# Split-precision products in a fused AdaLN, attention and expert kernel: the terms of the rounded part ahead of the term of the remainder

### What is the reference?

```python
h = x_cond @ W.T + b + 2.0 * (x_cond @ A[slot]) @ Bm[slot]   # per batch
q, k, v = h @ Wq, h @ Wk, h @ Wv        # 32 query heads, 8 groups of keys/values, D = 128
q, k = rope(q), rope(k)
probs = softmax(where(causal, q @ k.T * D**-0.5, -inf))
x = x + (probs @ v) @ Wo + bo           # 64 items: 8 groups x 8 batches, 4 heads each
h = polyval(coeffs[::-1], x)            # degree 7
gate = softmax([h, text/vision ratio] @ gate_w + gate_b); top 2 of 3 by the first token
x = x + sum_i share_i * (act_i(h @ w1_i + b1_i) @ w2_i + b2_i)   # tanh, gelu or silu
```

### What does the change do?

In `output` and `values` all matmuls whose operand is the rounded part come first and wait only for that part; the wait for the remainder stands behind them, and then come the matmuls with the remainder. `down` (the second products of the experts) is split in the same way, and its four weight slices with a run-time address are formed in both loops. `up` keeps its order of matmuls; only the helper is written out. The number of matmuls and their shapes stay as they were. The counts of `s_last_heads` now stand in the second loop.

```diff
@@ -1441,20 +1441,25 @@
             def output(m):
 
                 g = m // 4
-                pe.wait_ge(s_oT_lo, m + 1)
+                pe.wait_ge(s_oT_hi, m + 1)
                 pe.wait_ge(s_lo, CHUNK["O", 2 * LOADED[m // 8] + g % 2, 3] + 1)
                 if m > 0:
                     pe.wait_ge(s_acc, m)
                 for r in range(REP):
-                    ins = three(bank(Y_BANK), [(oT_hi[:, r * P:(r + 1) * P], oT_lo[:, r * P:(r + 1) * P],
-                                                *weights(12 + g % 2 * REP + r, 0, C))], first=r == 0, last=r == REP - 1)
+                    w_hi, w_lo = weights(12 + g % 2 * REP + r, 0, C)
+                    pe.matmul(bank(Y_BANK), oT_hi[:, r * P:(r + 1) * P], w_hi, start=r == 0, stop=False)
+                    pe.matmul(bank(Y_BANK), oT_hi[:, r * P:(r + 1) * P], w_lo, start=False, stop=False)
+                pe.wait_ge(s_oT_lo, m + 1)
+                for r in range(REP):
+                    w_hi, _ = weights(12 + g % 2 * REP + r, 0, C)
+                    ins = pe.matmul(bank(Y_BANK), oT_lo[:, r * P:(r + 1) * P], w_hi, start=False, stop=r == REP - 1)
                     if m == ITEMS - 1 and r < REP - 1:
                         ins.then_inc(s_last_heads, 1)
                 ins.then_inc(s_Y, 1)
 
             def values(m):
 
-                pe.wait_ge(s_pT_lo, m + 1)
+                pe.wait_ge(s_pT_hi, m + 1)
                 if m == 0:
                     pe.wait_ge(s_hT, 8)
                     pe.wait_ge(s_zero, 1)
@@ -1462,7 +1467,10 @@
                 if m > 0:
                     pe.wait_ge(s_oT_lo, m)
                 v = v_at(m % 4, group(m) % 2)
-                three(bank(PV_BANK), [(V_hi[:, v], V_lo[:, v], pT_hi[:], pT_lo[:])]).then_inc(s_PV, 1)
+                pe.matmul(bank(PV_BANK), V_hi[:, v], pT_hi[:], start=True, stop=False)
+                pe.matmul(bank(PV_BANK), V_lo[:, v], pT_hi[:], start=False, stop=False)
+                pe.wait_ge(s_pT_lo, m + 1)
+                pe.matmul(bank(PV_BANK), V_hi[:, v], pT_lo[:], start=False, stop=True).then_inc(s_PV, 1)
 
             def gate_products(half):
 
@@ -1502,15 +1510,9 @@
             experts = {}
 
 
-            def moving(to, pairs, slot, e):
-
-                for k, (s_h, s_l) in enumerate(pairs):
-                    at = e * (KT * C) + (slot + k) * C
-                    w_hi, w_lo = W_hi[:, bass.ds(at, C)], W_lo[:, bass.ds(at, C)]
-                    pe.matmul(to, s_h, w_hi, start=(k == 0), stop=False)
-                    pe.matmul(to, s_l, w_hi, start=False, stop=False)
-                    ins = pe.matmul(to, s_h, w_lo, start=False, stop=(k == KT - 1))
-                return ins
+            def expert_weights(slot, e):
+                at = e * (KT * C) + slot * C
+                return W_hi[:, bass.ds(at, C)], W_lo[:, bass.ds(at, C)]
 
             def up(u):
 
@@ -1523,7 +1525,13 @@
                 if u > 1:
                     pe.wait_ge(s_pre, u - 1)
                 at = lambda k: slice(k * B * P + r * P, k * B * P + (r + 1) * P)
-                moving(bank(u % 2), [(hT_hi[:, at(k)], hT_lo[:, at(k)]) for k in range(KT)], 0, experts[u]).then_inc(s_up, 1)
+                to = bank(u % 2)
+                for k in range(KT):
+                    w_hi, w_lo = expert_weights(k, experts[u])
+                    pe.matmul(to, hT_hi[:, at(k)], w_hi, start=k == 0, stop=False)
+                    pe.matmul(to, hT_lo[:, at(k)], w_hi, start=False, stop=False)
+                    ins = pe.matmul(to, hT_hi[:, at(k)], w_lo, start=False, stop=k == KT - 1)
+                ins.then_inc(s_up, 1)
 
             def turn(u):
 
@@ -1540,7 +1548,7 @@
 
             def down(u):
 
-                pe.wait_ge(s_a_lo, u + 1)
+                pe.wait_ge(s_a_hi, u + 1)
                 if u == 0:
                     pe.wait_ge(s_lo, len(CHUNKS))
                     pe.wait_ge(s_oT_lo, ITEMS)
@@ -1548,8 +1556,16 @@
                 if u > 1:
                     pe.wait_ge(s_moe, u - 1)
                 hi, lo = a_hl[u % 2]
-                moving(bank(DOWN_BANKS[u % 2]), [(hi[:, k * P:(k + 1) * P], lo[:, k * P:(k + 1) * P]) for k in range(KT)],
-                       12, experts[u]).then_inc(s_down, 1)
+                to = bank(DOWN_BANKS[u % 2])
+                for k in range(KT):
+                    w_hi, w_lo = expert_weights(12 + k, experts[u])
+                    pe.matmul(to, hi[:, k * P:(k + 1) * P], w_hi, start=k == 0, stop=False)
+                    pe.matmul(to, hi[:, k * P:(k + 1) * P], w_lo, start=False, stop=False)
+                pe.wait_ge(s_a_lo, u + 1)
+                for k in range(KT):
+                    w_hi, _ = expert_weights(12 + k, experts[u])
+                    ins = pe.matmul(to, lo[:, k * P:(k + 1) * P], w_hi, start=False, stop=k == KT - 1)
+                ins.then_inc(s_down, 1)
 
             for n in range(FIRST, LAST):
                 if live(n - 2):
```

### What did one profiled run look like?

The page is one execution under the profiler, slowest core; times in us unless marked ns, Lnnn a source line. Parts: engine busy times, 40 slices in busy tenths (PEclk is TensorE's granted clock), DMA queues, the critical chain, the costliest instruction groups (busy, mean ns, idle before and its releaser), DMA issues.

```text
span 726.7 us, 12226 instructions
## 1 busy us (share of the span) xinstructions
PE 709.3 (98%) x3663; PEld 595.6 (82%) x3663; DVE 423.4 (58%) x974; ACT 458.5 (63%) x1250; POOL 514.5 (71%) x495
## 2 busy tenths in 40 slices
PE   8999999999999999999999999999999999898997
PEld 6788888888888888888888888888878877686785
DVE  4734555555555565465555567776557666987533
ACT  4756566566666766766566757777576747864642
POOL 4788789668777987795568548776998755923625
PEclk9999999999999999999999999999999999999999
DMA  8625012102222222221101111122233231300001
GB/s 258 172 59 182 0 31 74 44 21 67 60 74 60 86 73 83 64 73 45 30 29 45 58 30 43 59 70 63 59 88 132 85 88 44 130 2 30 30 15 44
DMA packets 52177, 49.07 MB, mean 68 GB/s; under 512 B 4418, under 2 KB 38610, under 8 KB 52114
## 3 DMA queue, kind: packets, MB, share of 16 engines
q1 hardware_dynamic: 50850, 46.39, 21.6%
q10 hardware_dynamic: 752, 1.12, 0.5%
q0 software_dynamic: 512, 0.79, 0.4%
HBM read 45.93 MB, written 2.10 MB: 66 GB/s over the span
## 4 chain that ended last, share of the span: by engine, by line
PE 86%; DVE 5%; ACT 3%; POOL 3%; issue 2%; ACTq 1%; DMA 0%; POOLq 0%; DVEq 0%
PE psum L1295 21%; PE psum L1296 21%; PE psum L1297 21%; PE psum L1437 7%; PE psum L1510 3%; PE psum L1511 3%; PE psum L1512 3%; PE psum L1423 2%; PE psum L1420 1%; POOL rot_s L1223 1%; PE psum L1344 1%; PE psum L1538 1%; PE psum L1347 1%; PE psum L1348 1%; POOL QT L1229 1%
## 5 line engine op out<-in xcount | busy, mean ns | idle before, releaser
L733 ACT ACTIVATE probs<-probs,neg_max 128x64 f32<-128x64 f32 (+1 forms) x256 | 93.0, 364 | 136.0 <-DVE neg_max L1072 136.0
L1193 POOL TENSOR_TENSOR W_lo<-raw,W_hi 128x512 fp32r<-128x512 f32 x132 | 170.9, 1316 | 5.0 <-ACT W_hi L576 5.0
L1271 POOL TENSOR_TENSOR probs<-probs,row_inv 128x128 f32<-128x128 f32 (+1 forms) x128 | 62.2, 508 | 133.5 <-DVE row_inv L895 133.5
L1295 PE MATMUL psum<-hT_hi,W_hi 128*128 128x512 f32 x320 | 130.0, 406 | 0.0
L1297 PE MATMUL psum<-hT_hi,W_lo 128*128 128x512 f32 x320 | 125.3, 391 | 0.0
L1296 PE MATMUL psum<-hT_lo,W_hi 128*128 128x512 f32 x320 | 125.1, 391 | 0.0
L1223 POOL TENSOR_TENSOR rot_s<-rot_s,tables 128x512 f32<-128x512 f32 x80 | 103.3, 1291 | 2.5 <-ACT rot_s L618 2.1
L1295 PE MATMUL psum<-W_hi,oT_hi 128*128 128x512 f32 x256 | 101.2, 395 | 3.9 <-DVE oT_lo L1044 3.8
L1296 PE MATMUL psum<-W_lo,oT_hi 128*128 128x512 f32 x256 | 100.1, 391 | 0.0
L1297 PE MATMUL psum<-W_hi,oT_lo 128*128 128x512 f32 x256 | 99.7, 390 | 0.0
L1037 DVE TENSOR_TENSOR acc<-psum,acc 128x512 f32<-128x512 f32 x64 | 43.9, 687 | 81.7 <-PE psum L1297 81.6
(11 more groups left out here) (219 smaller groups left out, 1513.6 us busy)
## 6 DMA issues: line engine op xcount, KB each, us to landing
raw<-in_L_attn_Wq SPq DMA_DIRECT2D x48, 256.0 KB, 2.8
raw<-in_L_attn_Wo SPq DMA_DIRECT2D x48, 256.0 KB, 2.8
raw<-in_L_ffn_w SPq DMA_DIRECT2D x20, 256.0 KB, 2.8
raw<-in_L_attn_Wk SPq DMA_DIRECT2D x12, 256.0 KB, 2.6
raw<-in_L_attn_Wv SPq DMA_DIRECT2D x12, 256.0 KB, 2.8
acc<-in_x SPq DMA_DIRECT2D x4, 512.0 KB, 5.3
out<-acc SPq DMA_DIRECT2D x8, 256.0 KB, 2.0
b_bc<-in_L_ffn_b SPq DMA_DIRECT2D x2, 768.0 KB, 5.6
```

Source lines behind the costliest of these rows:

```text
L733: ins = act.activation(part, part, ACT.Exp, bias=neg_max[:, col:col + 1], accum_out=row_sum[:, col:col + 1])
L1193: pool.tensor_tensor(packed_view(lo, kind), split_view(raw_of(i), kind), packed_view(hi.bitcast(F32), kind), ALU.subtract).then_inc(s_lo, 1)
L1271: ins = pool.tensor_tensor(part, part, inv[:, :, th:th + 1].to_broadcast([P, 2, (th + 1) * H64]), ALU.mult)
L1295: pe.matmul(to, s_h, m_h, start=first and i == 0, stop=False)
```

### How long did it take before?

| what | value |
|---|---|
| time, median of 3 | 731.93 us |
| time of the profiled execution | 728.4 us |
| span of the profiled execution | 726.7 us |
| TensorE matmul busy (PE) | 709.3 us, 98% |
| VectorE (DVE) / ScalarE (ACT) / GpSimd (POOL) busy | 423.4 / 458.5 / 514.5 us |
| TensorE's share of the chain that ended last | 86% |
| PE busy, 60 to 570 us | 509.36 of 510 us |
| PE / DVE busy, 570 to 590 us | 18.09 / 12.72 of 20 us |
| PE / DVE busy, 590 to 610 us | 20.00 / 10.86 of 20 us |
| PE / DVE busy, 610 to 636 us | 22.07 / 23.95 of 26 us, granted clock 0.99 |
| PE / DVE busy, 636 to 660 us | 21.54 / 19.97 of 24 us, granted clock 0.94 |
| PE / DVE busy, 674 to 717 us | 42.59 / 18.16 of 43 us |

### What did the forecast say?

TensorE, busy 98% of the span, was taken to bound the kernel. Gains of 1.5 us ahead of 610 us, 0.25 for VectorE's idle and 0.8 in the experts, rounded down to 2.3, gave 729.7 us, range 727.7 to 731.5.

### Faster or slower?

Run time went down by 0.62%.

The changed kernel took 726.61 us, median of 6 runs (725.02 to 728.43), beside 731.36 us for the kernel before (729.02 to 733.54, 6 runs). The ratio is 0.9938, 95% interval 0.9912 to 0.9964: faster by 4.75 us, or 0.6%.

The account below looks back on a forecast made before the run.

Parts of the forecast that it names:

- nothing can be won but the idle time: Whole kernel: TensorE is busy 98% of the span and the same matmuls run afterwards, so only idle before `output` and `down` counts.
- a danger, by which longer waiting for `h` would lose 1.4 us again: At 635.70 us: TensorE waits longer for `h`, granted clock falls for longer; losing 1.4 us twice ends at 733.5; slower 0.07.
- The new order of the matmuls is worth nothing by itself: Whole kernel: the same matmuls run afterwards, so only shorter idle time gains; no term was counted for their order.
- `values` gives nothing: In `values`: no wait of TensorE for `pT_lo` shows in the profile, so splitting it gains nothing.
- In the long wait about 0.7 us of 1.73 is won: At 582 us, before `output`: TensorE starts soon after `oT_hi`; the remainder arrives under eight matmuls of 0.23 us each.
- For all waits ahead of 610 us: Waits for a remainder before 610 us: estimated 1.5 us won by the long wait's rule, all shifting what follows.
- From 612 to 636 us VectorE sets the pace: Earlier `output` there mostly waits again; only VectorE's idle of 0.25 us passes on; the 2.60 us `h` wait stays or grows.
- The two waits for `a_lo` give 0.8 us: In the experts: waits of 0.69 us at 656.87 and 0.45 us nearly vanish, counted as 0.8 us for both.
- The sum of 2.55 us: Whole kernel: 1.5 + 0.25 + 0.8 us, rounded down to 2.3 us for what other waits catch.
- The danger that ScalarE's last rounding of weights would start later: Behind the moved `s_last_heads`: the last rounding of weights starts later, named with the clock danger; no separate size given.

### Why was the prediction right in its direction and wrong in its size?

The measured gain is 4.75 us (731.36 to 726.61 us). Its main cause is that TensorE starts `output` and `down` on the rounded part while VectorE still writes the remainder: in the longest wait TensorE started 0.12 us after the end of the rounded part instead of 0.78 us, and with the same order of matmuls but every wait in its old place the gain was gone (731.47 us, ratio 1.0007). The path gets about 3 us shorter by it: 2.8 us by the mean times less an estimated loss to the clock (each run's span times one minus its mean granted clock), and 3.5 us between the kernels before and after when three of TensorE's waits near the end are filled in both with matmuls of unused result (727.59 and 724.07 us). The other 1.2 to 2 us is TensorE's granted clock: by that estimate an average run of the kernel before loses 4.6 us to half clock, one of the changed kernel 2.5 us.

- **The step that failed: nothing can be won but the idle time, since the same matmuls run afterwards.** The matmuls stay, but not the clock they run at, and the forecast's sum had no term for that. The granted clock entered only as a danger, by which longer waiting for `h` would lose 1.4 us again. It was sized from a single profiled execution with a mean clock of 0.998, a loss of 0.002 x 726.7 = 1.5 us, while 35 runs of the same kernel had 0.989 to 0.996 and lost 4.6 us on average. So there was more to win than the forecast saw: the loss fell by 2.0 us, although the wait for `h` grew. That TensorE's idle time costs clock was shown by filling three waits of the kernel before with 16 matmuls of unused result: 731.89 to 727.59 us, ratio 0.9939 (0.9926 to 0.9952), with the loss falling from 4.7 to 0.9 us.
- The new order of the matmuls is worth nothing by itself: right. With every wait still up front the kernel took 731.47 us, ratio 1.0007 (0.9991 to 1.0022).
- `values` gives nothing, as no wait for `pT_lo` shows: right. With `values` alone changed, the ratio was 1.0001 (0.9986 to 1.0016).
- In the long wait about 0.7 us of 1.73 is won, and the remainder arrives under the first eight matmuls: right. TensorE started 0.12 us after the end of `oT_hi` instead of 0.78 us, and the first matmul with the remainder came 1.3 us after the remainder was written. For all waits ahead of 610 us 1.5 us was forecast; from the first addition of an output to 583 us, the three traces with the new `output` are 1.5 us shorter than the five with the old one. With `output` alone changed the kernel was 2.6 us faster, of which 1.4 us is path by the estimate.
- From 612 to 636 us VectorE sets the pace and passes on only its own idle of 0.25 us: right; 1.5 us at 583 us had become 1.8 us at the last addition over the same traces. TensorE's wait for `h` grew from 2.6 to 3.1 us.
- The two waits for `a_lo` give 0.8 us: near for the path (1.0 us with `down` alone changed), but by luck, and too small for the time (2.0 us). In the traces of the two kernels with filled waits, laid side by side, the first wait gave 0.5 us. The second gave nothing: the wait for the router's result took it over, and both traces needed 16.42 us from the `down` behind `late_h` to the `up` behind the router. In its place came a third wait of about 0.3 us at the first `down`, which had been missed, since it lay under the recorded end of the transposes ahead of it and stood in no list of waits.
- The sum of 2.55 us was rounded down to 2.3 for what other waits catch, which took it further from the path's 2.8 us or more. And the forecast started from 731.93 us; the runs beside the change gave 731.36 us for the kernel before, which is 0.6 us of the 3.1 us between the forecast of 729.7 and the 726.61 us measured.
- The danger that ScalarE's last rounding of weights would start later, as it waits for the heads of the last `output` to be done with them: small. It waited 0.26 us for TensorE, and no wait of TensorE for these weights shows in the trace of the changed kernel.

The Trainium skill, in "TensorE: Matmul & The Clock Gate", section "Part 1: The HAM clock gate", says that "the default state is throttled, and activity releases the throttle", and that the number of slow matmuls at a kernel's start varies from run to run. The traces fit that rule: matmuls started 0.43 us apart after TensorE's waits and 0.23 us apart later, and the mean clock of one and the same kernel ran from 0.989 to 0.996. The same page, under "HAM oscillation", tells of a kernel that lost time because TensorE fell to half clock after each wait for DMA; here the waits are for VectorE, of 1.7 to 3.1 us, and half clock followed some of them.

What stays open: which of the idle times brings the clock down how often. The three waits were filled together, and no run separated the earlier ones near 576, 583 and 612 us, which the change shortened and the filling left alone; one trace with the old waits was at half clock behind the one at 583 us too. Why the change, with a longer wait for `h`, loses less is therefore argued only from its fewer and shorter waits elsewhere. The mean for the change rests on six runs, that for the changed kernel with its waits filled on four.

### What carries over to other kernels?

Where an operand comes in two parts of which one is ready first, put all products with the ready part ahead and the wait for the other behind them: it costs no matmul, and gains, per wait, at most the time by which the second part is later (0.7 us here). It gains this only where there is a wait, which can also hide under the recorded end of the matmuls ahead, and where no other wait further on takes it over. On a kernel bound by TensorE, size the clock from many runs and not from the profiled one: its loss was 1.5 us in one execution and 4.6 us on average. A wait ahead of dense work costs its own length and perhaps half clock after it; a few matmuls of unused result in a wait that can't be shortened were worth 4.3 us here, in a kernel of 732 us.

### What did the runs show of the hardware that was not expected?

Useless matmuls made the kernel before faster by nearly as much as the whole change did (4.3 us for 16 of them, beside 4.75 us; 2.5 us on top of the change for 20, from 726.61 to 724.07 us). They also narrowed the spread: 727.07 to 728.31 us over 6 runs, where the kernel before had 728.78 to 733.40 us over 35. Much of what looked like noise of the measurement was TensorE's granted clock.
